# Two buffers for the exponentials of VectorE, later products, and 512 more columns on VectorE in 16 of 32 units

### Which function is being tuned?

```python
B, S, E = x.shape                       # 8, 512, 128; H = 16 heads of D = 8
Q, K, V = proj(Wq, bq), proj(Wk, bk), proj(Wv, bv)
cos_pm = jnp.cos(phase_modulators)      # 16 channels x 16 heads
def wl_step(acc, wl):
    cpm, iw = wl
    m = cpm[None, :, None, None]
    scores = jnp.einsum('bhqd,bhkd->bhqk', Q * m, K * m) * SCALE
    scores = scores * jnp.cos(KERR * scores * scores)
    attn = jax.nn.softmax(scores, axis=-1)
    out = jnp.einsum('bhqk,bhkd->bhqd', attn, V)
    return (acc + out * iw, None)
acc, _ = jax.lax.scan(wl_step, acc0, (cos_pm, interference_weights))
combined = acc / WL_CHANNELS
```

### What was edited?

`x_p` gets two halves, and pieces go to them by turns; a piece waits for the products of the piece two before it instead of the one before it. The products of pieces 0 to 3 are issued one step later. Two copies and turns move with them: copy 4 from step 14 to step 15, turn 4 from step 15 to 16 (step 15 is step 0 of the next unit). In units 0 to 15 ScalarE computes 6,656 columns of channel 14 instead of 7,168, and VectorE's piece 4 has 1,536 instead of 1,024. The tables of the last unit stay.

```diff
-SHARED_B = 2
-ACT_LAST = T * X_COLS - (NB - SHARED_B) * S
+SHARED_B = (1, 2)
+ACT_LAST = [T * X_COLS - (NB - b) * S for b in SHARED_B]
...
-PRODUCT_STEPS = {5: 0, 7: 1, 10: 2, 14: 3, WA + 1: 4}
-COPY_STEPS = {2: 0, 5: 1, 8: 2, 11: 3, 14: 4, WA + 1: 5}
-TURN_STEPS = {4: 0, 7: 1, 10: 2, 13: 3, WA: 4, WA + 2: 5}
+PRODUCT_STEPS = {6: 0, 8: 1, 11: 2, WA: 3, WA + 1: 4}
+COPY_STEPS = {2: 0, 5: 1, 8: 2, 11: 3, WA: 4, WA + 1: 5}
+TURN_STEPS = {4: 0, 7: 1, 10: 2, 13: 3, WA + 1: 4, WA + 2: 5}
...
-        x_p = sb("x_p", [P, X_COLS])
-        x_next = x_p[:]
+        x_p = sb("x_p", [P, 2, X_COLS])
+        x_next = x_p[:, 0, :]
...
-                            nc.scalar.activation(probs[:, (p + w) % 2, 0:ACT_LAST], s_t[:, p, 0:ACT_LAST], ACT.Exp,
+                            nc.scalar.activation(probs[:, (p + w) % 2, 0:ACT_LAST[g]], s_t[:, p, 0:ACT_LAST[g]], ACT.Exp,
...
-            w, start, cols = (W - 1, n * X_COLS, X_COLS) if n < T else (WA - 1, ACT_LAST, T * X_COLS - ACT_LAST)
+            w, start, cols = (W - 1, n * X_COLS, X_COLS) if n < T else (WA - 1, ACT_LAST[u // H], T * X_COLS - ACT_LAST[u // H])
...
-            at, y, t = x_n[:, 0:cols], x_y[:, 0:cols], x_p[:, 0:cols]
+            at, y, t = x_n[:, 0:cols], x_y[:, 0:cols], x_p[:, piece % 2, 0:cols]
...
-                dve.wait_ge(s["piece_used"], piece + 1)
+                dve.wait_ge(s["piece_used"], max(piece, 1))
...
-            for b in range(NB) if n < T else range(SHARED_B, NB):
-                at = b * S if n < T else (b - SHARED_B) * S
+            for b in range(NB) if n < T else range(SHARED_B[u // H], NB):
+                at = b * S if n < T else (b - SHARED_B[u // H]) * S
...
-                                        x_p[:, at:at + S], start=(n == 0), stop=(n == T - 1 or (n == T and u < UNITS - 1)))
+                                        x_p[:, (u * PIECES + n) % 2, at:at + S], start=(n == 0), stop=(n == T - 1 or (n == T and u < UNITS - 1)))
...
-                            for b in range(SHARED_B if w == WA - 1 and kt == T - 1 else NB):
+                            for b in range(SHARED_B[g] if w == WA - 1 and kt == T - 1 else NB):
```

More of the change, by code:

```diff
@@ L1374, in _ @@
                                     start=(kt == 0 and w in FIRST_OF),
-                                    stop=(w in LAST_OF and kt == (T - 2 if u == UNITS - 1 and w == WA - 1 and b >= SHARED_B else T - 1)))
+                                    stop=(w in LAST_OF and kt == (T - 2 if u == UNITS - 1 and w == WA - 1 and b >= SHARED_B[g] else T - 1)))
                         last.then_inc(s["pv_done"], 1)
```

### What did one profiled run look like?

The page is one execution under the profiler, slowest core; times in us unless marked ns, Lnnn a source line. Parts: engine busy times, 40 slices in busy tenths (PEclk is TensorE's granted clock), DMA queues, the critical chain, the costliest instruction groups (busy, mean ns, idle before and its releaser), DMA issues.

```text
span 3429.8 us, 47798 instructions
## 1 busy us (share of the span) xinstructions
PE 2729.3 (80%) x20611; PEld 781.1 (23%) x20611; DVE 3139.3 (92%) x3000; ACT 3336.5 (97%) x611; POOL 188.5 (5%) x319
## 2 busy tenths in 40 slices
PE   6788877888888888887788888877788777887875
PEld 2222222222222222222222222222222222222223
DVE  7999998999998998999999999999999999999987
ACT  7999999999999999999999999999999999999992
POOL 0000000000000000000001111100111101111000
PEclk8989999888989888999989999999999999999886
DMA  1000000000000000000000000000000000000001
GB/s 49 1 1 1 1 1 1 1 1 1 1 1 1 1 1 1 1 15 1 1 1 2 4 3 4 2 1 4 2 4 2 4 1 2 4 2 16 2 16 30
DMA packets 20792, 16.04 MB, mean 5 GB/s; under 512 B 4257, under 2 KB 18994, under 8 KB 20338
## 3 DMA queue, kind: packets, MB, share of 16 engines
q1 hardware_dynamic: 19314, 12.28, 1.2%
q10 hardware_dynamic: 1152, 0.53, 0.1%
q0 software_dynamic: 128, 0.26, 0.0%
HBM read 7.70 MB, written 5.37 MB: 4 GB/s over the span
## 4 chain that ended last, share of the span: by engine, by line
ACT 59%; issue 29%; ACTq 4%; DVE 4%; PE 3%; DMA 0%; POOL 0%; SPq 0%; DVEq 0%; POOLq 0%
ACT probs L681 55%; ACTq L671 4%; ACT probs L678 3%; PE psum L1371 2%; DVE m_pad L897 1%; ACTq L675 0%; DVE x_p L772 0%; DVE s_t L909 0%; DVE x_p L768 0%; DVE x_p L764 0%; PE psum L785 0%; DVE x_p L760 0%; DMA s_t<-in_L_attn_x_dram 0%; DVE probs L961 0%; PE psum L1087 0%
## 5 line engine op out<-in xcount | busy, mean ns | idle before, releaser
L681 ACT ACTIVATE probs<-s_t 128x8192 f32<-128x8192 f32 x447 | 3099.2, 7029 | 5.5 <-PE psum L1371 5.5
L1371 PE MATMUL psum<-probs,v_pad 128*27 128x512 f32 x15232 | 1999.8, 668 | 576.4 <-ACT probs L681 558.6
L1371 PEld LDWEIGHTS psum<-probs,v_pad 128*27 128x27 f32 x15232 | 487.0, 116 | 2023.5 <-issue 1109.7
L752 DVE SCALAR_TENSOR_TENSOR x_y<-s_t,c_last,x_2k 128x2048 f32<-128x2048 f32 (+1 forms) x160 | 344.5, 2153 | 2.4
L764 DVE SCALAR_TENSOR_TENSOR x_p<-x_p,x_y 128x2048 f32<-128x2048 f32 (+1 forms) x160 | 332.7, 2079 | 4.5
L772 DVE SCALAR_TENSOR_TENSOR x_p<-x_p,x_2k 128x2048 f32<-128x2048 f32 (+1 forms) x160 | 332.1, 2076 | 3.9
L768 DVE SCALAR_TENSOR_TENSOR x_p<-x_p 128x2048 f32<-128x2048 f32 (+1 forms) x160 | 331.7, 2073 | 2.4
L760 DVE SCALAR_TENSOR_TENSOR x_p<-x_y 128x2048 f32<-128x2048 f32 (+1 forms) x160 | 331.1, 2069 | 2.1 <-PE psum L785 2.1
L909 DVE COPY s_t<-psum 128x2048 f32<-128x2048 f32 x128 | 292.4, 2285 | 18.9 <-PE psum L871 18.3
L897 DVE TENSOR_REDUCE m_pad<-psum 128x4 f32<-128x2048 f32 x128 | 292.5, 2287 | 9.0 <-PE psum L831 7.9
L785 PE MATMUL psum<-x_p,v_pad 128*27 128x512 f32 x1152 | 179.5, 639 | 64.7 <-DVE x_p L772 63.9
(11 more groups left out here) (243 smaller groups left out, 1099.6 us busy)
## 6 DMA issues: line engine op xcount, KB each, us to landing
s_t<-in_L_attn_x_dram SPq DMA_DIRECT2D x4, 256.0 KB, 7.3
x_next_dram<-x_p SPq DMA_DIRECT2D x1, 1024.0 KB, 4.5
x_group<-x_next_dram SPq DMA_DIRECT2D x1, 1024.0 KB, 4.9
loop_memory<-in_L_attn_x_dram SPq DMA_DIRECT2D x8, 128.0 KB, 2.2
x_dram<-loop_memory SPq DMA_DIRECT2D x8, 128.0 KB, 1.8
out_dram<-loop_memory SPq DMA_DIRECT2D x8, 128.0 KB, 1.8
x_dram<-probs SPq DMA_DIRECT2D x2, 512.0 KB, 5.0
out_dram<-probs SPq DMA_DIRECT2D x2, 512.0 KB, 3.6
```

The lines of the kernel that those rows point to most:

```text
L681: nc.scalar.activation(probs[:, (p + w) % 2, :], s_t[:, p, :], ACT.Exp, scale=scales[(p + w) % 2]).then_inc(s["exp_done"], 1)
L752: nc.vector.scalar_tensor_tensor(out=y, in0=scores, scalar=scale, in1=at, op0=ALU.mult, op1=ALU.subtract) \
L1371: last = nc.tensor.matmul(products_of(u, wg)[L * b:L * b + SLOTS * A, :], v_pad[:, p, b * T + kt, c0:c0 + SLOTS * A], probs[:, (p + w) % 2 ...
```

### What were the times without the change?

| | before |
|---|---|
| time, median of 3 (lowest, highest) | 3427.47 us (3425.32, 3427.47) |
| profiled execution: its time; its span | 3432.05 us; 3429.8 us |
| busy, share of the span: ScalarE; VectorE; TensorE | 97%; 92%; 80% |
| busy in 100 to 1700 us: ScalarE; VectorE; TensorE | 1597.13; 1457.65; 1293.82 us |
| busy in 1700 to 3300 us: ScalarE; VectorE; TensorE | 1597.35; 1497.97; 1290.05 us |
| mean granted TensorE clock in these two stretches | 0.91; 0.92 |
| VectorE waited for TensorE's transposes (L1510 for L1341), 100 to 1650 us | 62.1 us in 34 waits |
| TensorE waited for VectorE's pieces (L785 for L772), 100 to 1650 us; whole span | 31.8 us in 24 waits; 63.9 us in 45 |
| ScalarE waited for TensorE (L681 for L1371), whole span | 5.5 us in 6 waits, longest 1.2 us |

### What happened to the run time?

Run time stayed within half a per cent, down by 0.26%.

| | before | after |
|---|---|---|
| time, median (lowest, highest), 14 runs each | 3427.43 us (3425.03, 3433.58) | 3419.18 us (3417.05, 3420.26) |
| ratio to before | | 0.9974, 95% interval 0.9967 to 0.9981 |
| profiled execution: its time; its span | 3432.05; 3429.8 us | 3419.97; 3417.7 us |
| busy in 100 to 1700 us: ScalarE; VectorE; TensorE | 1597.13; 1457.65; 1293.82 us | 1600.00; 1511.59; 1265.68 us |
| ScalarE's wait for TensorE before its exponentials | 5.5 us in 6 waits | none |

The account below looks back on a forecast made before the run. ScalarE, busy for 1597.13 of 1600 us, was taken as the bound. From 3427.5 us, 6.4 for moved columns and 1 for waits came off, giving 3420.1; predicted 3420 us, 8 times in 10 between 3415 and 3430.

Parts of the forecast that it names:

- ScalarE sets the pace: Units 0 to 15: time falls by the 512 columns of channel 14 that ScalarE drops per unit, 6.1 to 6.8 us.
- two estimates for 512 columns: ScalarE's exponentials of channel 14: 0.38 us from half of 761 ns, or 0.43 us at 0.833 ns a column.
- The sum: Whole kernel: 3427.5 - 6.4 - 1 = 3420.1 us, with 6.4 for ScalarE's columns and 1 for its waits.
- the rare waits of ScalarE: ScalarE's exponentials waited 5.5 us for TensorE in the whole program; 1 us of that was counted as going.
- both terms: The two gains in the forecast time: 6.4 us for ScalarE's moved columns and 1 us for its waits for TensorE.
- TensorE's waits for VectorE's pieces: Second buffer and later products remove them, and with them perhaps some of ScalarE's 5.5 us of waiting; counted 1 us.
- way to slower: Step 1 of each unit: lower clock makes ScalarE wait 1 us in most of 32 units; near 3440 us.
- the second buffer and the later products: Pieces of VectorE: together they take away TensorE's waits for VectorE; 1 us counted for ScalarE.
- VectorE keeps up: Units 0 to 15: VectorE gains 3.1 us a unit, to about 97.0 of 102.7 us, off the path.

Follow-up runs that it names:

- the first four experiments: Against before: columns alone, 3421.26 us. Against after: columns as before, 3424.80 us; order of before, 3421.87 us; one buffer, 3442.4 us.

### Why was the prediction right, and where its terms were off?

- **The main cause.** The prediction said that ScalarE sets the pace (busy for 1597.13 of the 1600 us from 100 to 1700) and that the time falls by what ScalarE no longer computes: 512 columns of exponentials in each of 16 units, 6.1 to 6.8 us. Shown: with the columns moved alone, one buffer and the old order, the kernel took 3421.26 us against 3427.16, 5.9 us less, of 8.25 us for the whole change. In the traces a unit went from 103.07 to 102.64 us, 0.43 us less, 6.9 us over the 16 units. The interval of that run, 0.9971 to 0.9989, is 3.8 to 9.9 us less and holds both figures.
- **The size of a column.** I had two estimates for 512 columns of ScalarE's exponential. One, half of the 761 ns between the forms of 8,192 and 7,168 columns, was too low at 0.38 us. The other, 0.833 ns a column from the forms of 8,192 and 2,048, gave 0.43 us and was right. The sum took 6.4 us, between the two, where the traces show 6.9. The 7,168 form has a bias operand that the 8,192 form lacks, and 1,024 x 0.833 = 853 ns is 92 ns more than 761. The Trainium skill, "ScalarE: Activation LUTs", section "What ACT_TABLE_LOAD costs", puts each pointer operand at about 93 ns, and this agrees. Such a fixed cost is not halved with the columns.
- **The waits that go.** I counted 1 us for the rare waits of ScalarE that end with the new order. It was a guess: no row gave a share of the 5.5 us that ScalarE waited in the profiled execution, which was itself 4.6 us slower than the median. The new order and the buffer alone took 3424.80 us, 2.4 us less than before (interval -5.1 to +1.0 us); 8.25 - 6.9 us from the traces leaves 1.35 us. So 1 us is not refuted, and may be too small. By the traces both terms were a little low, and their sum, 7.4 us, came out 0.85 us under the measured 8.25.
- **What makes a wait cost something.** The prediction named TensorE's waits for VectorE's pieces as the source of ScalarE's. Of the 45 waits only the five longest, 3.43 to 3.50 us, were followed by one of ScalarE. Behind the one looked at closely TensorE's granted clock was 0.73 and its next 40 matmuls took 1.74 us longer than at 1.00, while ScalarE stood for 1.24 us. The prediction had the lower clock only in its way to slower.
- **Who takes the waits away.** The prediction named the second buffer and the later products in one breath. That step was too coarse. The columns and the buffer with the old order left TensorE waiting 54.3 us for the pieces and took 3421.87 us, no better than the columns alone. The columns and the new order with one buffer took 3442.4 us, 23 us more than the whole change, since VectorE waited 154.7 us for its buffer. The order takes TensorE's waits away; the buffer is what the order needs, and neither brings a gain without the other.
- **VectorE keeps up.** Predicted: 3.1 us more a unit, 94.5% busy, off the path. For one of the five long operations of a piece the last piece had taken 1,225 ns with 1,024 columns; with 1,536 it took 1,758 (after, 100 to 1700 us):

```profile
L764 DVE SCALAR_TENSOR_TENSOR x_p<-x_p,x_y 128x1536 f32<-128x1536 f32 x16 | 28.1, 1758 | 0.6
```

  1758 - 1225 = 533 ns more, as forecast. VectorE was busy for 1511.59 of 1600 us, 94.5%, and its waits for TensorE's transposes fell from 62.1 to 28.5 us in 100 to 1650 us.
- **The way to slower.** I had named a wait of ScalarE for TensorE of 1 us in most units. It did not come: ScalarE waited 0.0 us. It is real a little further on: with 1,024 columns moved instead of 512, VectorE was busy for 97.3% and TensorE waited 2.1 us for it in every unit. Behind the wait the granted clock was 0.57, and ScalarE lost 0.2 us a unit.

### What carries over to other kernels?

When the pacing engine is busy for 99.8% of a stretch, price a change by the difference of its starts from one unit to the next, and use forms that differ in the size alone. A product that stands in the order at the step in which its operand gets done makes the consumer wait; put it a step later and give the operand a second buffer, both together, since here the buffer without the order gained nothing and the order without the buffer ended 15 us above the kernel before. Don't price a helper's lateness by the sum of the waits: 63.9 us of TensorE's waits cost ScalarE about 5 us in the profiled execution, through the five longest and the lower clock behind them. Before moving more work to the helper engine, look at what the pacing engine's neighbours wait for: at 94.5% busy the move was free, at 97.3% about half of the further gain was lost.

### What did the runs show of the hardware that was not expected?

The time of the kernel before goes with TensorE's granted clock, though TensorE is busy for only 80% of the span. Among the 27 runs beside the first four experiments, the slowest (3431.9 us) had a mean clock of 0.905 and the fastest (3424.61 us) 0.920. On the chip of the run with twice the columns its clock was 0.897 to 0.917 and its median 3433.72 us. The kernel after, whose 14 runs had 0.920 to 0.929, spread over 3.2 us only. The traces show the chain: TensorE idle for 3.43 us, a granted clock of 0.73 in the 6.23 us behind, a late product, ScalarE standing for 1.24 us. With twice the columns a wait of 2.1 us in each unit was followed by a clock of 0.57 in the next 8.02 us. That the clock accounts for the whole spread, or for the 6 us of the other chip, was not tested; no experiment set the clock, and a run with more waiting may show a lower one for that reason.

In the kernel after, the exponentials show a mean of 7100 ns where they showed 7029 before, yet fourteen of them take 96.9 us from start to start in both kernels. Here a recorded duration was no measure of the time that the operation costs its engine.
